# Four engines run the same work in another order: the in-order lists of a resident graph kernel

**Profiler page.** How to read it: one execution, slowest core, us unless ns; L and a number is a source line. 1 busy time by engine, 2 the same in 40 slices (tenths; PEclk the granted TensorE clock), 3 DMA queues, 4 the chain that set the end, 5 groups by cost and what they waited for, 6 DMA issues and landing times.

```text
span 234.5 us, 4326 instructions; the slowest of 8 cores (228.1 to 234.5 us)
## 1 busy us (share of the span) xinstructions
PE 198.1 (84%) x1436; PEld 180.8 (77%) x1436; DVE 168.7 (72%) x475; ACT 172.6 (74%) x505; POOL 118.6 (51%) x170
## 2 busy tenths in 40 slices
PE   0268898998799799999999999999999997877750
PEld 0258797787798698989788999989999995756540
DVE  2756899989986835867858745477658686698971
ACT  3168797879688745999999998989998547633362
POOL 5258769497031212392424669262478834465632
PEclk9997999999999956999999999999999999999995
DMA  6999928383746500000000000000000000000013
GB/s 153 280 338 318 325 113 200 71 194 76 168 105 155 119 0 0 0 3 1 0 4 0 0 3 0 3 0 1 3 0 0 3 0 0 4 1 0 0 44 135
DMA packets 8486, 16.53 MB, mean 70 GB/s; under 512 B 1296, under 2 KB 3600, under 8 KB 7952
## 3 DMA queue, kind: packets, MB, share of 16 engines
q1 hardware_dynamic: 8464, 16.26, 24.9%
HBM read 8.92 MB, written 1.05 MB: 42 GB/s over the span
## 4 chain that ended last, share of the span: by engine, by line
PE 57%; ACT 15%; DVE 8%; SPq 7%; DMA 6%; issue 4%; POOL 2%; ACTq 0%; POOLq 0%; DVEq 0%
PE ps L263 14%; PE ps L265 13%; PE ps L264 13%; SPq L341 6%; DMA xn<-in_x_n 3%; PE ps L1113 3%; DMA stacks<-kq 3%; PE ps L1206 2%; ACT m L544 2%; ACT sm L603 2%; PE ps L1232 2%; PE ps L1233 2%; PE ps L1217 2%; PE ps L1204 1%; ACT pT_hi L520 1%
## 5 line engine op out<-in xcount | busy, mean ns | idle before, releaser
L466 POOL TENSOR_TENSOR hT_lo<-he,hT_hi 128x512 fp32r<-128x512 f32 x16 | 20.7, 1305 | 11.8 <-ACT hT_hi L673 11.8
L603 ACT ACTIVATE sm<-ps,s1neg 128x128 f32<-128x128 f32 x64 | 22.8, 382 | 2.7 <-DVE s1neg L918 2.7
L398 POOL TENSOR_TENSOR n_ve<-n_mv,eps_t 128x2 f32<-128x2 f32 x20 | 4.6, 229 | 28.8 <-DVE n_mv L865 28.7
L263 PE MATMUL ps<-hT_lo,w_hi 128*128 128x256 f32 x64 | 18.4, 287 | 0.6 <-DVE hT_lo L846 0.6
L263 PE MATMUL ps<-w_lo,hT_hi 128*128 128x258 f32 x64 | 18.4, 288 | 0.0
L265 PE MATMUL ps<-w_hi,hT_hi 128*128 128x258 f32 x64 | 18.1, 282 | 0.0
L264 PE MATMUL ps<-w_hi,hT_lo 128*128 128x258 f32 x64 | 18.1, 282 | 0.0
L265 PE MATMUL ps<-hT_hi,w_hi 128*128 128x256 f32 x64 | 17.9, 280 | 0.0
L264 PE MATMUL ps<-hT_hi,w_lo 128*128 128x256 f32 x64 | 17.9, 279 | 0.0
L1232 PE MATMUL ps<-vals,pT_lo 128*128 128x128 f32 x64 | 16.4, 291 | 0.2
L1233 PE MATMUL ps<-vals,pT_hi 128*128 128x128 f32 x64 | 16.4, 292 | 0.0
(11 more groups left out here) (242 smaller groups left out, 849.6 us busy)
## 6 DMA issues: line engine op xcount, KB each, us to landing
stacks<-kq SPq DMA_DIRECT2D x48, 128.0 KB, 2.4
xt<-in_x_t SPq DMA_DIRECT2D x4, 256.0 KB, 6.6
xn<-in_x_n SPq DMA_DIRECT2D x4, 256.0 KB, 8.5
raw_Wqkvo<-in_weights SPq DMA_DIRECT2D x1, 1024.0 KB, 9.6
att_h<-in_att_rows SPq DMA_DIRECT2D x2, 512.0 KB, 12.0
raw_Wh<-in_weights SPq DMA_DIRECT2D x1, 1024.0 KB, 15.9
raw_Wout<-in_weights SPq DMA_DIRECT2D x1, 1024.0 KB, 19.1
raw_W<-in_weights SPq DMA_DIRECT2D x1, 1024.0 KB, 20.6
```

Of the source, the lines that this page charges most:

```text
L263: nc.tensor.matmul(dst, a[0], b[1], start=start, stop=False)
L466: nc.gpsimd.tensor_tensor(g.hT[1][:, h], g.he[:, h % 2].rearrange("p (c n) -> p c n", c=C), f(g.hT[0][:, h]), ALU.subtract).then_inc(S["h_ ...
L603: last = nc.scalar.activation(g.sm[:, r], g.bank(u % 2, slice(r * P, (r + 1) * P)), ACT.Exp, bias=g.s1neg[:, u % 2, r:r + 1], accum_out=g. ...
```

**Timings so far.**

| what | value |
|---|---|
| time, median of 2 runs | 234.79 us (233.52 to 236.07) |
| profiled execution, its own time | 236.27 us |
| span of its slowest core (core 5) | 234.5 us; the others 228.1 to 231.3 us |
| granted TensorE clock, mean of a core | 0.958 on core 5; 0.982 to 0.992 on the others |
| busy share on core 5 | PE 84%, ScalarE 74%, VectorE 72%, GpSimd 51% |
| chain that ended last, by engine | PE 57%, ScalarE 15%, VectorE 8%, SyncE's queue 7%, DMA 6% |

**Reference program.**

```python
x = _layernorm(x + _L0_gnn_ref(x, adj, W, a_src, a_dst))            # graph attention, 1 head, slope 0.2
x = _layernorm(x + _L1_gnn_ref(x, adj, Wq, bq, Wk, bk, Wv, bv, Wo, bo))  # masked attention, 8 heads of 32
x = _layernorm(x + _L2_gnn_ref(x, adj, W_heads, a_heads, W_out, a_out, w1, b1, w2, b2, gamma, beta))
#     graph attention with 4 heads of 256, then 1 head of 1024 -> 256, then a feed-forward part and a norm
x = _layernorm(x + _L3_gnn_ref(x, adj, W, b))                       # deg * (x Wi + b) + adj (x Wj)
```

**Patch.** Only the lists of GpSimd, ScalarE, VectorE and TensorE change. No instruction is added, dropped or altered, no buffer moves, and SyncE's list and the order of the loads stay. The lists hold the same entries in another order. The diff, cut to the first lines of ScalarE and VectorE and to all of TensorE's list:

```diff
--- before
+++ after
     "ACT": """
-        W0.0 x0.0 x0.1 wh_0.0 wh_1.0 Wq.0 wh_0.1 g0b.0 Wk.0 wh_1.1 g0c.0 x0.2 pt0.0 Wv.0 g0b.1 Wo.0 g0c.1 wh_0.2 pt0.1 wh_1.2
-        n0b.0 x1T.0 g0b.2 x0.3 Wh.0 q.0 g0c.2 k.0 n0b.1 wh_0.3 pt0.2 wh_1.3 v.0 x1T.1 g0b.3 q.1 g0c.3 Wout.0 pt0.3 v.1 k.1
-        n0b.2 w1.0 x1T.2 e0.0 p0.0 e1.0 o0.0 w2.0 q.2 k.2 p1.0 e2.0 W3.0 v.2 o1.0 n0b.3 p2.0 x1T.3 e0.1 p0.1 e3.0 o2.0 e1.1
...
+        W0.0 x0.0 x0.1 wh_0.0 wh_1.0 Wq.0 wh_0.1 x0.2 g0b.0 Wk.0 wh_1.1 g0c.0 Wv.0 pt0.0 g0b.1 wh_0.2 wh_1.2 Wo.0 g0c.1 pt0.1
+        g0b.2 g0c.2 n0b.0 Wh.0 x0.3 x1T.0 pt0.2 q.0 k.0 wh_0.3 n0b.1 v.0 x1T.1 Wout.0 q.1 n0b.2 wh_1.3 w1.0 w2.0 x1T.2 W3.0 v.1
+        g0b.3 k.1 g0c.3 e0.0 q.2 pt0.3 p0.0 e1.0 k.2 o0.0 v.2 p1.0 e2.0 e0.1 o1.0 p2.0 n0b.3 p0.1 e3.0 o2.0 x1T.3 e1.1 o0.1
...
     "DVE": """
-        masks.0 W0a.0 adj.0 adjo.0 wh_0.0 wh_1.0 wh_0.1 g0b.0 wh_1.1 g0c.0 pt0.0 g0b.1 av0.0 n0.0 g0c.1 pt0.1 wh_0.2 wh_1.2
-        av0.1 n0.1 x1T.0 g0b.2 Pa0.0 q.0 Pa1.0 k.0 wh_0.3 wh_1.3 g0c.2 pt0.2 x1T.1 v.0 g0b.3 av0.2 n0.2 q.1 Pa2.0 g0c.3 Pa3.0
-        v.1 pt0.3 s0.0 k.1 s1.0 x1T.2 av0.3 e0.0 p0.0 n0.3 Po0.0 o0.0 e1.0 q.2 s2.0 p1.0 k.2 Po1.0 v.2 s0.1 o1.0 e2.0 p2.0
-        x1T.3 s3.0 Po2.0 e0.1 p0.1 s1.1 Po3.0 o2.0 e3.0 e1.1 o0.1 q.3 s2.1 k.3 p3.0 e2.1 p1.1 s0.2 o3.0 s1.2 o1.1 oT.0 s3.1 v.3
...
+        W0a.0 masks.0 wh_0.0 adj.0 wh_1.0 adjo.0 wh_0.1 g0b.0 wh_1.1 g0c.0 pt0.0 wh_0.2 g0b.1 wh_1.2 av0.0 n0.0 g0c.1 g0b.2
+        pt0.1 g0c.2 Pa0.0 Pa1.0 x1T.0 av0.1 pt0.2 n0.1 Pa2.0 av0.2 q.0 k.0 n0.2 wh_0.3 v.0 x1T.1 Pa3.0 q.1 wh_1.3 Po0.0 x1T.2
+        v.1 g0b.3 k.1 s0.0 g0c.3 s1.0 e0.0 q.2 pt0.3 p0.0 av0.3 k.2 o0.0 e1.0 n0.3 s2.0 v.2 p1.0 s0.1 Po1.0 o1.0 e2.0 p2.0 e0.1
+        s3.0 p0.1 s1.1 Po2.0 o2.0 x1T.3 e3.0 e1.1 o0.1 s0.2 s1.2 s2.1 p3.0 Po3.0 e0.2 e2.1 p1.1 o3.0 q.3 b3.0 k.3 e1.2 o1.1
...
     "PE": """
-        wh_0.0 wh_1.0 wh_0.1 g0a.0 wh_1.1 ka.0 pt0.0 g0a.1 kb.0 av0.0 wh_0.2 pt0.1 wh_1.2 av0.1 g0a.2 x1T.0 kc.0 q.0 k.0 wh_0.3 wh_1.3 pt0.2 v.0 x1T.1 g0a.3 av0.2 q.1 ka.3 kj.3 pt0.3 v.1 k.1 kd.3 ke.3 s0.0 x1T.2 s1.0 av0.3 kf.3 p0.0 q.2 o0.0 k.2 s2.0 p1.0 v.2 o1.0 kg.3 s0.1 p2.0 x1T.3 kh.3 s3.0 o2.0 p0.1 ki.3 s1.1 q.3 o0.1 p3.0 k.3 s2.1 p1.1 v.3 s0.2 o3.0 s1.2 o1.1 oT.0 p0.2 s3.1 p2.1 wo.0 p1.2 o0.2 p3.1 o2.1 s0.3 o1.2 o3.1 s2.2 s1.3 x2T.0 s3.2 p0.3 oT.1 p2.2 er.0 wo.1 o0.3 o2.2 p3.2 p1.3 g2a0.0 g2a1.0 x2T.1 o3.2 o1.3 s2.3 er.1 s3.3 g2d0.0 oT.2 g2a0.1 p2.3 g2d1.0 g2a1.1 wo.2 o2.3 gx0.0 p3.3 g2d0.1 gx1.0 o3.3 x2T.2 hT0.0 hT1.0 er.2 g2d1.1 oT.3 hT2.0 gx0.1 wo.3 gx1.1 g2a0.2 hT3.0 hT0.1 g2a1.2 hT1.1 hT2.1 x2T.3 wh3_0.0 hT3.1 er.3 wh3_1.0 g2a0.3 g2d0.2 g2d1.2 g3a.0 g2a1.3 wh3_0.1 wh3_1.1 pt3.0 g2d0.3 gx0.2 g3a.1 g2d1.3 gx1.2 av3.0 gx0.3 hT0.2 o3T.0 pt3.1 hT1.2 gx1.3 av3.1 f1.0 hT2.2 hT0.3 o3T.1 hT3.2 f2.0 hT1.3 hT2.3 f1.1 hT3.3 wh3_0.2 wh3_1.2 f2.1 g3a.2 wh3_0.3 pt3.2 wh3_1.3 x3T.0 av3.2 g3a.3 mm0.0 pt3.3 o3T.2 av3.3 f1.2 mm1.0 o3T.3 x3T.1 f2.2 am.0 f1.3 mm0.1 f2.3 mm1.1 x3T.2 mm0.2 mm1.2 am.1 x3T.3 am.2 mm0.3 mm1.3 am.3""",
+        wh_0.0 wh_1.0 wh_0.1 g0a.0 wh_1.1 ka.0 wh_0.2 pt0.0 kb.0 g0a.1 wh_1.2 av0.0 pt0.1 g0a.2 x1T.0 av0.1 kc.0 pt0.2 q.0
+        av0.2 k.0 wh_0.3 v.0 x1T.1 q.1 wh_1.3 x1T.2 v.1 g0a.3 k.1 ka.3 s0.0 kj.3 s1.0 q.2 pt0.3 kd.3 ke.3 p0.0 k.2 av0.3 o0.0
+        v.2 s2.0 p1.0 kf.3 s0.1 o1.0 kg.3 p2.0 p0.1 s3.0 s1.1 o2.0 x1T.3 o0.1 p3.0 kh.3 s0.2 s1.2 s2.1 p1.1 ki.3 q.3 o3.0 k.3
+        p0.2 o1.1 oT.0 v.3 p1.2 s3.1 o0.2 p2.1 wo.0 o1.2 p3.1 o2.1 s2.2 o3.1 s3.2 s0.3 x2T.0 oT.1 p2.2 s1.3 er.0 wo.1 p0.3 o2.2
+        p3.2 g2a0.0 o0.3 g2a1.0 p1.3 x2T.1 o3.2 o1.3 er.1 s2.3 oT.2 g2a0.1 g2d0.0 s3.3 g2a1.1 g2d1.0 wo.2 gx0.0 p2.3 gx1.0 o2.3
+        g2d0.1 g2d1.1 hT0.0 p3.3 hT1.0 gx0.1 x2T.2 o3.3 hT2.0 gx1.1 er.2 oT.3 hT3.0 hT0.1 g2a0.2 g2a1.2 wo.3 hT1.1 hT2.1
+        wh3_0.0 hT3.1 x2T.3 wh3_1.0 er.3 g2d0.2 g2d1.2 g3a.0 g2a0.3 g2a1.3 wh3_0.1 wh3_1.1 gx0.2 pt3.0 g2d0.3 g2d1.3 g3a.1
+        gx1.2 av3.0 gx0.3 hT0.2 pt3.1 o3T.0 hT1.2 gx1.3 f1.0 hT2.2 hT0.3 av3.1 hT3.2 hT1.3 hT2.3 f2.0 o3T.1 hT3.3 wh3_0.2
+        wh3_1.2 f1.1 g3a.2 wh3_0.3 pt3.2 wh3_1.3 av3.2 x3T.0 g3a.3 f2.1 pt3.3 o3T.2 av3.3 f1.2 mm0.0 o3T.3 f2.2 f1.3 x3T.1
+        mm1.0 f2.3 x3T.2 am.0 mm0.1 mm1.1 mm0.2 mm1.2 am.1 x3T.3 mm0.3 am.2 mm1.3 am.3""",
...
```

More of the change, by code:

```diff
@@ L56 @@
     "POOL": """
[L57 to L60, removed]
@@ L61 @@
-        g3s.2 n3.0 n2.1 n3.1 g3s.3 x3T.0 o3T.2 f1h.2 x3T.1 o3T.3 n2.2 f1h.3 n3.2 x3T.2 n2.3 n3.3 n4.0 x3T.3 n4.1 n4.2 n4.3""",
-    "ACT": """
-        W0.0 x0.0 x0.1 wh_0.0 wh_1.0 Wq.0 wh_0.1 g0b.0 Wk.0 wh_1.1 g0c.0 x0.2 pt0.0 Wv.0 g0b.1 Wo.0 g0c.1 wh_0.2 pt0.1 wh_1.2
-        n0b.0 x1T.0 g0b.2 x0.3 Wh.0 q.0 g0c.2 k.0 n0b.1 wh_0.3 pt0.2 wh_1.3 v.0 x1T.1 g0b.3 q.1 g0c.3 Wout.0 pt0.3 v.1 k.1
-        n0b.2 w1.0 x1T.2 e0.0 p0.0 e1.0 o0.0 w2.0 q.2 k.2 p1.0 e2.0 W3.0 v.2 o1.0 n0b.3 p2.0 x1T.3 e0.1 p0.1 e3.0 o2.0 e1.1
[L66 to L74, removed]
@@ L75 @@
-    "DVE": """
-        masks.0 W0a.0 adj.0 adjo.0 wh_0.0 wh_1.0 wh_0.1 g0b.0 wh_1.1 g0c.0 pt0.0 g0b.1 av0.0 n0.0 g0c.1 pt0.1 wh_0.2 wh_1.2
-        av0.1 n0.1 x1T.0 g0b.2 Pa0.0 q.0 Pa1.0 k.0 wh_0.3 wh_1.3 g0c.2 pt0.2 x1T.1 v.0 g0b.3 av0.2 n0.2 q.1 Pa2.0 g0c.3 Pa3.0
-        v.1 pt0.3 s0.0 k.1 s1.0 x1T.2 av0.3 e0.0 p0.0 n0.3 Po0.0 o0.0 e1.0 q.2 s2.0 p1.0 k.2 Po1.0 v.2 s0.1 o1.0 e2.0 p2.0
-        x1T.3 s3.0 Po2.0 e0.1 p0.1 s1.1 Po3.0 o2.0 e3.0 e1.1 o0.1 q.3 s2.1 k.3 p3.0 e2.1 p1.1 s0.2 o3.0 s1.2 o1.1 oT.0 s3.1 v.3
[L80 to L88, removed]
@@ L89 @@
-    "PE": """
-        wh_0.0 wh_1.0 wh_0.1 g0a.0 wh_1.1 ka.0 pt0.0 g0a.1 kb.0 av0.0 wh_0.2 pt0.1 wh_1.2 av0.1 g0a.2 x1T.0 kc.0 q.0 k.0 wh_0.3 wh_1.3 pt0.2 v.0 x1T.1 g0a.3 av0.2 q.1 ka.3 kj.3 pt0.3 v.1 k.1 kd.3 ke.3 s0.0 x1T.2 s1.0 av0.3 kf.3 p0.0 q.2 o0.0 k.2 s2.0 p1.0 v.2 o1.0 kg.3 s0.1 p2.0 x1T.3 kh.3 s3.0 o2.0 p0.1 ki.3 s1.1 q.3 o0.1 p3.0 k.3 s2.1 p1.1 v.3 s0.2 o3.0 s1.2 o1.1 oT.0 p0.2 s3.1 p2.1 wo.0 p1.2 o0.2 p3.1 o2.1 s0.3 o1.2 o3.1 s2.2 s1.3 x2T.0 s3.2 p0.3 oT.1 p2.2 er.0 wo.1 o0.3 o2.2 p3.2 p1.3 g2a0.0 g2a1.0 x2T.1 o3.2 o1.3 s2.3 er.1 s3.3 g2d0.0 oT.2 g2a0.1 p2.3 g2d1.0 g2a1.1 wo.2 o2.3 gx0.0 p3.3 g2d0.1 gx1.0 o3.3 x2T.2 hT0.0 hT1.0 er.2 g2d1.1 oT.3 hT2.0 gx0.1 wo.3 gx1.1 g2a0.2 hT3.0 hT0.1 g2a1.2 hT1.1 hT2.1 x2T.3 wh3_0.0 hT3.1 er.3 wh3_1.0 g2a0.3 g2d0.2 g2d1.2 g3a.0 g2a1.3 wh3_0.1 wh3_1.1 pt3.0 g2d0.3 gx0.2 g3a.1 g2d1.3 gx1.2 av3.0 gx0.3 hT0.2 o3T.0 pt3.1 hT1.2 gx1.3 av3.1 f1.0 hT2.2 hT0.3 o3T.1 hT3.2 f2.0 hT1.3 hT2.3 f1.1 hT3.3 wh3_0.2 wh3_1.2 f2.1 g3a.2 wh3_0.3 pt3.2 wh3_1.3 x3T.0 av3.2 g3a.3 mm0.0 pt3.3 o3T.2 av3.3 f1.2 mm1.0 o3T.3 x3T.1 f2.2 am.0 f1.3 mm0.1 f2.3 mm1.1 x3T.2 mm0.2 mm1.2 am.1 x3T.3 am.2 mm0.3 mm1.3 am.3""",
+        W0.0 x0.0 x0.1 g0s.0 x0.2 Wq.0 g0s.1 Wk.0 Wv.0 g0s.2 Wo.0 n0.0 x0.3 xr.0 n0.1 Wh.0 n0.2 g0s.3 xr.1 Wout.0 w1.0 w2.0
@@ new lines @@
+        W3.0 xr.2 n0.3 o0.0 xr.3 o1.0 o2.0 o0.1 o3.0 o1.1 n1.0 o0.2 o1.2 o2.1 o3.1 x2.0 xb.0 n1.1 o2.2 x2.1 o0.3 o3.2 g2c0.0
+        g2c1.0 xb.1 o1.3 g2c0.1 g2c1.1 n1.2 o2.3 hh0.0 o3.3 hh1.0 hh2.0 x2.2 xb.2 hh3.0 hh0.1 g2c0.2 n1.3 hh1.1 g2c1.2 hh2.1
+        hh3.1 g3s.0 g2c0.3 g2c1.3 g3s.1 x2.3 xb.3 o3T.0 hh0.2 hh1.2 f1h.0 hh0.3 hh2.2 hh3.2 hh1.3 n2.0 o3T.1 hh2.3 hh3.3 g3s.2
+        n3.0 x3T.0 g3s.3 f1h.1 o3T.2 n2.1 f1h.2 o3T.3 n3.1 n2.2 f1h.3 n3.2 x3T.1 n2.3 n3.3 x3T.2 x3T.3 n4.0 n4.1 n4.2 n4.3""",
@@ new lines @@
+    "ACT": """
+        W0.0 x0.0 x0.1 wh_0.0 wh_1.0 Wq.0 wh_0.1 x0.2 g0b.0 Wk.0 wh_1.1 g0c.0 Wv.0 pt0.0 g0b.1 wh_0.2 wh_1.2 Wo.0 g0c.1 pt0.1
+        g0b.2 g0c.2 n0b.0 Wh.0 x0.3 x1T.0 pt0.2 q.0 k.0 wh_0.3 n0b.1 v.0 x1T.1 Wout.0 q.1 n0b.2 wh_1.3 w1.0 w2.0 x1T.2 W3.0 v.1
+        g0b.3 k.1 g0c.3 e0.0 q.2 pt0.3 p0.0 e1.0 k.2 o0.0 v.2 p1.0 e2.0 e0.1 o1.0 p2.0 n0b.3 p0.1 e3.0 o2.0 x1T.3 e1.1 o0.1
+        p3.0 e0.2 e2.1 p1.1 o3.0 q.3 k.3 e1.2 o1.1 p0.2 oT.0 v.3 p1.2 e3.1 p2.1 o0.2 o1.2 p3.1 o2.1 n1b.0 x2.0 o3.1 e2.2 x2T.0
+        oT.1 p2.2 e0.3 er.0 e3.2 p0.3 e1.3 g2b0.0 o2.2 p3.2 n1b.1 o0.3 x2.1 p1.3 g2b1.0 x2T.1 o3.2 g2c0.0 o1.3 er.1 g2c1.0 oT.2
+        g2b0.1 g2d0.0 e2.3 g2d1.0 g2c0.1 g2b1.1 gx0.0 p2.3 g2c1.1 gx1.0 e3.3 o2.3 g2d0.1 g2d1.1 hT0.0 p3.3 n1b.2 hT1.0 hh0.0
+        gx0.1 x2T.2 o3.3 hT2.0 gx1.1 hh1.0 er.2 hh2.0 x2.2 oT.3 hT3.0 hT0.1 g2b0.2 hh3.0 g2b1.2 hh0.1 g2c0.2 hT1.1 hT2.1 hh1.1
+        n1b.3 wh3_0.0 g2c1.2 x2T.3 hT3.1 wh3_1.0 hh2.1 er.3 hh3.1 g2d0.2 g2d1.2 g2b0.3 g3b.0 g2c0.3 g2b1.3 wh3_0.1 g3c.0 g2c1.3
+        wh3_1.1 x2.3 gx0.2 pt3.0 g2d0.3 g2d1.3 gx1.2 g3b.1 av3.0 g3c.1 gx0.3 hT0.2 o3T.0 pt3.1 hT1.2 hh0.2 gx1.3 f1.0 f1h.0
+        hT2.2 hh1.2 hT0.3 av3.1 hT3.2 hh0.3 hh2.2 hT1.3 hh3.2 o3T.1 hh1.3 hT2.3 hT3.3 wh3_0.2 hh2.3 hh3.3 wh3_1.2 g3b.2 g3c.2
+        wh3_0.3 n3b.0 pt3.2 f1.1 wh3_1.3 f1h.1 x3T.0 g3b.3 av3.2 g3c.3 pt3.3 o3T.2 av3.3 f1.2 f1h.2 mm0.0 o3T.3 n3b.1 f1.3
+        f1h.3 x3T.1 mm1.0 n3b.2 x3T.2 mm0.1 mm1.1 mm0.2 n3b.3 mm1.2 x3T.3 mm0.3 mm1.3 n4b.0 n4b.1 n4b.2 n4b.3""",
@@ new lines @@
+    "DVE": """
+        W0a.0 masks.0 wh_0.0 adj.0 wh_1.0 adjo.0 wh_0.1 g0b.0 wh_1.1 g0c.0 pt0.0 wh_0.2 g0b.1 wh_1.2 av0.0 n0.0 g0c.1 g0b.2
```

(12 more changed lines are left out.)

**Forecast.** Time could move only through waits, with VectorE and TensorE nearly full from 28 us; pair 0's x1T 5.0 us late, less 3 us credited, gave +2 us: 236.8 us, range 230 to 242 us.

**After the run.** Run time went up by 5.4%.

The changed kernel takes 247.3 us (median of 11 runs, 246.13 to 248.56), the kernel before 234.59 us (10 runs, 232.82 to 237.55). The ratio is 1.0544, interval 1.0505 to 1.0582: 12.7 us slower, above the predicted range. Executions in which one half of the chip ran at a lower clock, or which were over 1.5% slower than the kernel's fastest, are left out of all ratios and of the times of the experiments.

What follows compares the result with a forecast made beforehand.

Steps and rivals of the forecast that it cites:

- the first delay: VectorE, pair 0's x1T behind the first two product groups: starts at about 31.9 us instead of 26.91, 5.0 us late.
- ScalarE's part of the delay: ScalarE's own list: pair 0's x1T put behind Wh.0 and x0.3, claimed shorter than VectorE's 5.0 us; no size given.
- the credit: Pair 2's work done earlier, less filler before first scores, TensorE idle at 40 to 60 us: 3 of 5 us back.
- The possible gain: Pair 3's scores lose copy wait and low clock (80 to 100 us); without Pa0 wait, about 229.5 us; over 2% faster: 0.15.

**Why the prediction was wrong.**

**The main cause.** The new order puts work that nobody needs soon ahead of the entries that feed TensorE. So pair 0's layer 1 began 4.8 us late (first matmul at 32.75 us, before at 27.93 us, medians of the cores), pair 2's x1T (the transposed input of layer 1, in two halves) 5.4 us late, and the loss was not won back: 247.3 us against 234.59 us.

Part of this work is three groups of once-per-core weight products on VectorE: two ahead of pair 0's x1T, one ahead of pair 2's. Put alone into the old order, with every other list as it was, the first two make the kernel 241.4 us (ratio 1.025, interval 1.013 to 1.036) and all three 246.1 us (ratio 1.042, interval 1.028 to 1.056), where the change made 247.3 us (1.054, interval 1.051 to 1.058). By the ratios, that is about 10 of the 12.7 us, so these moves are enough for most of a loss of this size. In the changed kernel, taking the third group back is worth 3.5 us (243.78 us; 2.6 us by the ratios), not far from the 4.8 us that it costs in the old order. For the first two groups the new order has a second hold at the same place, told below.

**Right in size, in part by luck: the first delay.** The prediction had x1T of pair 0 5.0 us late behind the products. It was 4.8 us late in the median of the cores (32.02 against 27.18 us); TensorE's first layer-1 matmuls were 4.8 us late and the copies of q and k 5.4 us. But the products were not the only hold. With them put back behind x1T in the changed kernel, x1T was still 4.0 us late (31.18 us) and the first layer-1 matmul 4.2 us, on no core with a wait for x1T's low half. The prediction called ScalarE's part of the delay shorter; it was shorter by 0.8 us.

**Wrong: the credit.** The step that failed is "I credit 3 us of the 5", for work of pair 2 pulled ahead and for idle time of TensorE between 40 and 60 us. Neither gave anything back.

The work pulled ahead went in front of pair 0. Entries of pair 2 now stand ahead of pair 0's norm on ScalarE and VectorE, and TensorE waited 3.12 or 3.13 us for that norm on all eight cores, where it had waited at most 0.35 us. Behind this wait the granted clock was 0.50 to 0.79 on every core from 28 to 30 us (1.00 before, on all eight), and on the slowest core it stayed at 0.50 for nearly all of 30 to 40 us, with 29 matmuls. That the entries of pair 2 make this wait is read from the lists and the trace; no run put them alone into the old order. Nor did pair 2 gain by it: its x1T began 5.4 us later than before.

The idle time didn't take the delay up either. With the first two product groups put alone into the old order, the shift of x1T went from 5.7 us at pair 0 to 7.5 us at pair 1 and stayed at 7.5 and 7.6 us for pairs 2 and 3. It grew because the wait also takes the clock: after 5.42 us of waiting TensorE's matmuls came 0.214 us apart, at 1.2 GHz, for 4.7 us, instead of 0.12 us. So this delay was worth 5.8 us at the end (interval 3.0 to 8.5), not 2.

The Trainium skill ("TensorE: Matmul & The Clock Gate", section "HAM oscillation — how this bites in real kernels") tells of batches of matmuls that each start cold because the wait ahead of them let the clock fall; the 0.214 us steps behind the 5.42 us wait agree.

**Wrong: a term left out.** The prediction didn't speak of the third group, ahead of pair 2's x1T. Its last product takes 4.40 us instead of 0.42 us: it starts 0.3 us after a 4.37 us subtraction of GpSimd begins and ends 0.3 us after it. The prediction priced the products that it did count by their durations in the old place; in the new place other work stood beside them, and on the slowest core the first two groups took 5.3 us instead of 3.6 us.

**The possible gain didn't come.** The prediction's way to a faster kernel was that pair 3's scores would follow more work and no longer wait for their stacked copies, nor meet a low clock at 80 to 100 us. On the slowest core they still wait 1.56 us for the copies (1.51 us on the slowest core before), and in that stretch seven cores that had run at a clock of 1.00 ran at 0.83 to 0.96.

**What undoing showed, and what stays open.** Putting the first two groups back behind x1T in the changed kernel gave no gain (248.0 and 248.6 us), and all three back gave 246.41 us. So a first theory, that undoing them would bring the kernel near 238 us, fell. Three reasons show in the traces. TensorE's wait for pair 0's norm stays. ScalarE, whose list has a 1.90 us weight cast and a 0.6 us copy ahead of the same x1T, starts its half at 30.2 us in the changed kernel (median, 26.55 us before) and no sooner without the products. And the products then lie beside another 4.6 us subtraction of GpSimd and hold pair 1, whose x1T went from 40.80 to 45.25 us. The products are thus enough to make most of the loss in the old order; in the new one they are not the only thing that holds pair 0, and how the loss is shared between them and the other lists was not isolated. The copies of pairs 1 and 2, which now follow each other in one run of 24 and stand in the chain from 60 to 76 us, weren't tested by themselves. Three kernels joined from halves of both orders were 248.2 to 252.0 us, slower than either parent or close to the slower one, and divide nothing.
